# Seven maximum items of unit 1, not two, ahead of unit 0, in an attention and expert block on one Trainium2 core

## What was changed

The tables that place the items are replaced by one list that holds for every unit, in which "i" is an item, "s" the joining of maxima and "t" the turn. The numbers of the uses of `ms` now come from a list of all uses (`place_in_order`); for the old order it gives the numbers of the old formula `u * MI + n`.

```diff
-        AT_START = 2
-        TILES_OF_STEP_0 = [2, 3, 3, 2, 3, 3, 2, 0, 0, 0, 0, 0]
...
+        AT_START, BEFORE_ROWS = 7, 4
+        STEP_USES = ["ii", "ii", "ii", "i", "ii", "ii", "iis", "t", "ii", "ii", "ii", "i"]
+        plan = body_uses(STEP_USES, AT_START, NI)
...
-        WARM = [30, 35, 1, 10, 12, 6]
+        WARM = [30, 35, 1, 4, 2, 6]
...
@@ VectorE, ahead of unit 0
+            dve.wait_ge(parts_written[0][0], 16 * PARTS * 2)
+            dve.wait_ge(s["later_ready"], 1)
             for n in range(AT_START):
                 read_item(1, 1, n)
...
@@ TensorE, ahead of unit 0
-            turn_max(0, 0)
+            turn_max(0, 0, NI)
             pe.wait_ge(stack_loaded[1], stack_count(1, 1))
-            for n in range(AT_START):
+            for n in range(BEFORE_ROWS):
                 score_item(1, 1, n)
-            keep_warm(WARM[4], 0)
+                keep_warm(WARM[4], 0)
             pe.wait_ge(mrow_stored[0], mrow_count(0, 0))
-            pe.wait_ge(s["scores_read"], MI + AT_START)
+            between = list(range(BEFORE_ROWS, AT_START))
             for n in range(LEAD):
                 for h in range(HG):
                     score(0, 0, n, h)
-                    if n or h:
-                        keep_warm(1, 7)
+                    if h % 2 and between:
+                        score_item(1, 1, between.pop(0))
```

More of the change, by code:

```diff
@@ L106, in attention_steps, with body_uses @@
     return [(c, kb, max(0, kb - 4 * c) * P) for c in range(2) for kb in range(4 * c + 4)]
[L109 to L117, removed]
+def body_uses(steps, first, count):
+    done, uses = first, []
+    for step in steps:
+        uses.append([])
+        for what in step:
+            if what == "i":
+                uses[-1].append(("max", 1 + done // count, done % count))
+                done += 1
+            else:
+                uses[-1].append(({"s": "split", "t": "turn"}[what], 1, count))
+    return uses
 def block_program(nc, x, w_projs, router, w_experts, b2, rope_t, consts, masks, out,
@@ L277, in block_program @@
         block = ctx.enter_context(nc.Block())
-        FIRST, TURN = 8, 7
+        FIRST = 8
         LEAD = 2
-        TILES_OF_STEP = [2, 2, 2, 1, 2, 2, 2, 0, 2, 2, 2, 1]
-        plan = plan_items(TILES_OF_STEP, FIRST, TURN)
-        assert sum(map(len, plan)) == NI
-        AT_START = 2
-        TILES_OF_STEP_0 = [2, 3, 3, 2, 3, 3, 2, 0, 0, 0, 0, 0]
-        assert AT_START + sum(TILES_OF_STEP_0[:TURN]) == NI
-        plan_0 = [[(1, AT_START + sum(TILES_OF_STEP_0[:j]) + i) for i in range(n)] if j < TURN else plan[j]
-                  for j, n in enumerate(TILES_OF_STEP_0)]
-        def plan_of(u, j):
-            return (plan_0 if isinstance(u, int) and u == 0 else plan)[j]
+        AT_START, BEFORE_ROWS = 7, 4
+        STEP_USES = ["ii", "ii", "ii", "i", "ii", "ii", "iis", "t", "ii", "ii", "ii", "i"]
+        plan = body_uses(STEP_USES, AT_START, NI)
+        def plan_of(u, j):
+            return [(kind, u + a, n) for kind, a, n in plan[j] if more(u, a)]
+        PROJECTS = {(LAST + 2, 8): 0, (LAST + 2, 10): 1, (LAST + 3, 1): 2}
+        uses = [("max", 0, n) for n in range(NI)] + [("turn", 0, NI)] + [("max", 1, n) for n in range(AT_START)]
+        BEFORE_UNITS = len(uses)
+        for u in range(UNITS):
+            if u == MIDDLE:
+                HALFWAY = len(uses)
+            for j in range(NS):
+                uses += [x for x in plan_of(u, j) if x[0] != "split"]
+                if (u, j) in PROJECTS:
+                    uses.append(("project", PROJECTS[u, j], 0))
+        uses.append(("project", B - 1, 0))
+        assert len(set(uses)) == len(uses) == UNITS * MI + B
+        place_in_order = {x: i for i, x in enumerate(uses)}
         PREPARED = {(2, "k"): 1, (2, "ks"): 1, (2, "v"): 1, (2, "logits"): 1, (3, "q"): 1, (3, "qs"): 1, (3, "k"): 1,
@@ L335, in hides, with hidden_before @@
             return u > 0 and len(subs) == 1 and subs[0][0] // CK == subs[0][1]
+        def hidden_before(u, n):
+            same = [x for x in uses[:place_in_order["max", u, n]]
+                    if x[0] == "max" and hides(x[1], x[2]) and x[2] % 2 == n % 2]
+            return place_in_order[same[-1]] + 1 if same else 0
         def share_of(table, r, i):
@@ L410, in store_max_rows @@
             def store_max_rows(u, par, halves=range(2)):
-                sp.wait_ge(s["scores_read"], (u + 1) * MI)
+                sp.wait_ge(s["scores_read"], place_in_order["turn", u, NI] + 1)
                 for g in halves:
@@ L803, in _ @@
             act.wait_ge(stack_loaded[0], 32 + 12 * 16)
-            act.wait_ge(s["scores_read"], MI)
+            act.wait_ge(s["scores_read"], place_in_order["turn", 0, NI] + 1)
             for n in range(2):
@@ L974, in split_max, with copy_rows @@
                 last.then_inc(s["mneg_ready"], 1)
[L976 to L977 removed]
+            def copy_rows(u, r, _):
+                at = place_in_order["turn", u, NI]
+                dve.wait_ge(s["scores_made"], at + 1)
                 dve.wait_ge(s["mneg_ready"], 2 * u + 2)
@@ L999, in unit @@
                         heads_out(u, HEADS_AT.index(j))
[L1000 to L1006, removed]
+                    for kind, w, n in plan_of(u, j):
+                        {"max": read_item, "split": split_max, "turn": copy_rows}[kind](w, w % 4, n)
                     if u < G:
@@ L1282, in score_item @@
                 hp, subs = ITEMS[n]
-                at = ms[(r * MI + n) % 2]
-                if not (isinstance(u, int) and u * MI + n < 2):
-                    pe.wait_ge(s["scores_read"], u * MI + n - 1)
+                use = place_in_order["max", u, n]
+                at = ms[use % 2]
+                if use >= 2:
+                    pe.wait_ge(s["scores_read"], use - 1)
                 both = len(subs) == 2 and all(qb // CK == c for qb, c, _ in subs)
@@ L1363, in products, with use_maxima @@
                 return last
+            def use_maxima(kind, u, n):
+                {"max": score_item, "turn": turn_max}[kind](u, u % 4, n)
             def unit(u, r):
@@ L1367, in unit @@
                     ahead, n = divmod(j + LEAD, NS)
-                    todo = [(u + a, (r + a) % 4, m) for a, m in plan_of(u, j) if more(u, a)]
+                    todo = [x for x in plan_of(u, j) if x[0] != "split"]
                     if ahead and n == 0 and more(u, 1):
@@ L1381, in unit @@
                                 score(u + ahead, (r + ahead) % 4, n, h)
-                        if todo and j not in HEADS_AT:
-                            score_item(*todo.pop(0))
+                        if todo and todo[0][0] == "max" and j not in HEADS_AT:
+                            use_maxima(*todo.pop(0))
                         if i == 0:
                             first_products(u, r, j)
[L1386 to L1389, removed]
+                    for x in todo:
+                        use_maxima(*x)
                     second_products(r, j)
```

68 lines of the change are left out of this document (35 added, 33 removed).

## The program it belongs to

```python
xn = layernorm(x)                                   # over 128 channels
q, k, v = xn @ Wq.T, xn @ Wk.T, xn @ Wv.T           # 16 heads of 8; q and k rotated (RoPE)
attn = softmax(causal(q k^T / sqrt(8))) v @ Wo.T
probs = softmax(xn @ router_w.T)                    # 8 experts, best 2 kept, weights made to sum to 1
moe = sum over the two of weight * (relu(xn w1^T + b1) w2^T + b2)
out = x + attn + moe
```

## Where the time went without the edit

| | |
|---|---|
| median of three runs | 724.39 us (722.64 to 725.66) |
| span of the profiled execution | 727.7 us (the page gives no other time of that execution) |
| TensorE matmul busy | 687.2 us, 94% |
| VectorE busy | 575.7 us, 79% |
| ScalarE busy | 443.8 us, 61% |
| GpSimd busy | 261.2 us, 36% |
| mean granted TensorE clock | 0.974 |

### One profiled run, no edit

The page is one execution under the profiler, slowest core; times in us unless marked ns, Lnnn a source line. Parts: engine busy times, 40 slices in busy tenths (PEclk is TensorE's granted clock), DMA queues, the critical chain, the costliest instruction groups (busy, mean ns, idle before and its releaser), DMA issues.

```text
span 727.7 us, 18476 instructions
## 1 busy us (share of the span) xinstructions
PE 687.2 (94%) x6054; PEld 395.3 (54%) x6054; DVE 575.7 (79%) x1338; ACT 443.8 (61%) x962; POOL 261.2 (36%) x308
## 2 busy tenths in 40 slices
PE   8799898999999999999999999999999999999996
PEld 3456433434444444444999999974444443444543
DVE  6956758998898898998666666668989989999624
ACT  3354115665776766767666766647767677567470
POOL 2565401205546556563000000004444444454641
PEclk9899979989999999999999999999999999999998
DMA  8499952052662751551422222253515426018034
GB/s 233 117 239 242 228 120 31 4 97 56 120 118 67 149 117 41 90 89 42 112 68 69 69 69 69 68 132 59 79 37 84 67 42 99 21 44 198 24 87 118
DMA packets 64622, 69.36 MB, mean 95 GB/s; under 512 B 9935, under 2 KB 52431, under 8 KB 64491
## 3 DMA queue, kind: packets, MB, share of 16 engines
q1 hardware_dynamic: 60394, 60.07, 37.9%
q0 software_dynamic: 4096, 8.40, 4.5%
q10 hardware_dynamic: 64, 0.02, 0.0%
HBM read 41.11 MB, written 26.67 MB: 93 GB/s over the span
## 4 chain that ended last, share of the span: by engine, by line
PE 27%; DVE 19%; issue 5%; DMA 1%; ACT 1%; SPq 1%; ACTq 0%; DVEq 0%
DVE mx L889 9%; PE bank L1410 8%; PE bank L1428 8%; DVE q_high L881 5%; PE bank L1361 3%; PE bank L1326 2%; PE bank L1454 1%; PE bank L1300 1%; PE bank L1419 1%; DVE xn_all L1028 1%; PE bank L1292 1%; DVE xnT L994 1%; PE bank L1468 1%; DVE mx L881 1%; DMA early<-heads_d 1%
## 5 line engine op out<-in xcount | busy, mean ns | idle before, releaser
L764 ACT ACTIVATE probs<-bank 128x512 f32<-128x512 f32 (+2 forms) x640 | 313.6, 555 | 180.1 <-PE bank L1326 159.9
L889 DVE TENSOR_REDUCE mx<-bank 128x2 f32<-128x1024 f32 (+2 forms) x200 | 219.7, 1129 | 44.2 <-PE bank L1300 34.1
L666 POOL TENSOR_SCALAR_AFFINE_SELECT probs<-probs 128x512 f32<-128x512 f32 x128 | 87.4, 684 | 318.0 <-ACT probs L764 313.8
L1326 PE MATMUL bank<-stack 64*128 64x512 f32 (+3 forms) x768 | 188.6, 426 | 8.6 <-ACT probs L764 6.8
L1361 PE MATMUL bank<-probs,vst 128*32 128x256 f32 (+2 forms) x2560 | 192.0, 374 | 2.5 <-POOL probs L666 1.5
L1326 PEld LDWEIGHTS bank<-stack 64*128 64x128 f32 x768 | 87.1, 185 | 130.6 <-ACT probs L764 72.6
L1292 PE MATMUL bank<-stack 64*128 64x512 f32 (+3 forms) x768 | 148.2, 383 | 4.4 <-DVE mx L881 2.5
L881 DVE CUSTOM_DVE_ANT_0 q_high<-bank,later_s 128x384 bf16<-128x384 f32 (+1 forms) x240 | 134.4, 618 | 3.1 <-PE bank L1292 2.6
L1292 PEld LDWEIGHTS bank<-stack 64*128 64x128 f32 x768 | 74.8, 189 | 44.2 <-issue 16.3
L1361 PEld LDWEIGHTS bank<-probs,vst 128*32 128x32 f32 x2560 | 51.4, 108 | 81.0 <-issue 60.1
L649 POOL DMA_INDIRECT k_high<-slots_out_d,slot x64 | 61.6, 962 | 55.3 <-ACT probs L764 50.2
(11 more groups left out here) (138 smaller groups left out, 471.6 us busy)
## 6 DMA issues: line engine op xcount, KB each, us to landing
stack<-parts_d SPq DMA_DIRECT2D x96, 128.0 KB
slots_in_d<-const_s SPq DMA_DIRECT2D x4, 1152.0 KB, 10.2
tiles_s<-slots_in_d SPq DMA_DIRECT2D x72, 64.0 KB, 1.8
slots_out_d<-k_high SPq DMA_DIRECT2D x72, 64.0 KB, 1.6
early<-in_w_experts SPq DMA_DIRECT2D x8, 514.0 KB
stack<-parts_d SPq DMA_DIRECT2D x64, 64.0 KB
parts_d<-probs SPq DMA_DIRECT2D x8, 512.0 KB, 6.1
heads_d<-xnT SPq DMA_DIRECT2D x124, 18.0 KB
```

The source lines that it names most:

```text
L666: pool.affine_select(out=t, in_=t, compare_op=ALU.is_ge, fill=0.0, base=0, pattern=[[0, HG], [1, P]], channel_multiplier=-1).then_inc(s["d ...
L764: nc.scalar.activation(to, src, ACT.Exp, scale=SCALE).then_inc(s["probs_made"], 1)
L889: v.tensor_reduce(to, src.rearrange("p g (a k) -> p g a k", k=w), AX_X, ALU.max, negate=True).then_inc(s["scores_read"], 1)
L1326: made = mm(st_of(u, n, i)[:, col:col + HALF - q0], kstk[r][g][:, hp, kb * P:(kb + 1) * P], qstk[r][g][:, hp, c * HALF + q0:(c + 1) * HALF ...
```

## Forecast, written ahead of the run

A usual unit was taken as bound by VectorE's reading, TensorE close behind, with VectorE idle just before unit 0. Gains of 1.1 + 1.3 + 4.9 = 7.3 us off 724.4 gave 717.1 us, range 713.0 to 723.0.

## On the chip

Run time went down by 0.96%.

The changed kernel takes 716.91 us (median of four runs, 715.69 to 718.89) beside 724.06 us for the kernel before on the same chip: ratio 0.9904, 95% interval 0.9875 to 0.9932. It is 7 us faster; 717.1 was forecast. Two repeats gave 0.9903 (0.9872 to 0.9933) and 0.9895 (0.9859 to 0.9931). All medians here are over all runs of a kernel, but a run more than 1.5% above the fastest of its kernel is left out of the ratios.

What follows compares the result with a forecast made beforehand.

Steps and rivals of the forecast that it cites:

- Term C: Unit 0 becomes a unit of 13 items like unit 2, 19.02 us instead of 23.96: 4.9 us gained.
- Term B: Eight first scores without throw-away matmuls, bound by three banks, take 3.7 us instead of 5.03: 1.3 us gained.
- Term A: Fewer throw-away matmuls ahead of unit 0's turn: first score at 104.4 instead of 105.50, 1.1 us gained.
- The two new waits: Ahead of VectorE's reads, for a store of q and for the mask; costed at nothing.
- Term D: From unit 1's turn on nothing is moved and the expert stage moves along: 0 gained.
- rival 2: The slow-clock spell at 145, at the change of units, disappears too: 9.9 us gained, 714.5 us; chance 0.25.
- Rival 1: The clock stays low over the front ahead of unit 0: 719.0, or 723.4 if until unit 0 runs; chance 0.20.
- Rival 4: Unit 0 keeps its length, held by ScalarE and three banks, or the gain is lost later: 723; chance 0.07.

Runs made afterwards that it cites:

- front_only: Changed kernel with the new front only, two items ahead of unit 0 and 18 in its steps as before: 724.29 us, ratio 1.0018 to the kernel before.
- same_again: The changed kernel once more, unaltered, as a reference: 717.03 us, ratio 0.9903 to the kernel before.
- before_turn_four: The kernel before with four throw-away matmuls ahead of unit 0's turn instead of ten: 724.58 us, ratio 1.0026.
- five_ahead: Changed kernel with five items of unit 1 ahead of unit 0, so 15 in unit 0's steps: 719.35 us, ratio 0.9957 to the kernel before.
- nine_ahead: Changed kernel with nine items ahead of unit 0, five of them ahead of the rows, 11 in unit 0: 719.17 us, ratio 0.9938.
- three_before_rows: Changed kernel with three items ahead of the wait for unit 0's rows and four among the first scores: 716.52 us, ratio 0.9869.
- turn_after_ten: Changed kernel with ten throw-away matmuls ahead of unit 0's turn, not four: 719.87 us, ratio 0.9922 to the kernel before.
- no_warm: Changed kernel without throw-away matmuls ahead of unit 0's turn and behind the four items: 719.34 us, ratio 0.9937 to the kernel before.
- warm45: Changed kernel with 45 throw-away matmuls, not 35, in the row while the routing is computed: 718.66 us, ratio 0.993 to the kernel before.

## Afterwards

### Why the prediction was right, step by step

*Term C, unit 0* (4.9 forecast): right, and it is the change. It measured 5.8 from step 0 to the turn (23.96 to 18.16). The earlier trace rows of the kernel before held a slow spell of 3.4 us, which its price puts at 1.3; I had named the spell and not taken it off, and without it the gain is 4.5. And unit 0 isn't quite unit 2: its VectorE work from step 0 is 17.36 us, not 18.84, since unit 2's stretch also holds reads and a copy left over from the unit ahead. The dose shows the cause: turn to turn 32.9, 29.7 and 27.9 us with 18, 15 and 13 items at a clock of 0.95 and 0.94, and no further fall with 12 or 11. From step 0 to the turn, which leaves the front out, it is 22.7 (23.96 less the spell, an estimate), then 19.96, 18.21, 18.57 and 18.78 at full clock with 18, 15, 13, 12 and 11 items.

*Term B, the first scores* (1.3 forecast): measured 3.52 us, from 104.33 to 107.85, against 5.03, so 1.5. ScalarE's row without gaps is the step as told. In front_only it shows at equal clock and not in the medians: there no work took the place of the seven throw-away matmuls, and the clock fell.

*Term A, the first turn and the rows* (1.1 forecast): this is the weak step. From the maxima to the first score it was 5.87 before, 4.77 forecast, 4.80 in same_again and 6.27 in the profile after, where a slow spell lay on the items. The time after was right at full clock. But what it was subtracted from, the turn that is 2 us late behind eleven throw-away matmuls, was the low clock of one execution. The step failed where it read 4.1 us for that row as a property of the kernel. At full clock, by my estimate, the eleven end with the maxima, and the 3.9 us from the turn to the first score then put the first score of the kernel before 4.0 us behind them. The changed kernel's 4.8 are 0.8 later, so this term was then a loss and not a gain. In before_turn_four the earlier turn gave nothing. The two new waits ahead of VectorE's reads cost nothing, as reckoned: in the profile after the first read begins at 99.35, right behind the two copies.

*Term D, what follows*: in the profiles unit 1's stretch lost its spell (31.10 to 28.65), as rival 2 said. I can't say how often it is there: of the kernels with 18 items in unit 0, the profiles of before and before_turn_four have it (145 to 152 in both), and front_only's doesn't.

*Rival 1* showed in its milder form: the profile after has a spell in the front (99.8 to 103.2), and those of five_ahead, nine_ahead and three_before_rows have one as long in the same stretch. The forms that last into unit 0 showed in turn_after_ten (from 108.9 to 119.2) and in no_warm, which throws nothing away there; both were still faster than before. *Rival 4* is out: unit 0 did get shorter. What it says of ScalarE and the banks comes true only below 13 items. With 12, TensorE is busy for 17.68 of 18.57 us, and its one wait in unit 0 is for ScalarE (0.3 us) and no longer for VectorE.

So the forecast named the right mechanism, and that it came so near to 717 us is partly luck. At full clock the terms are about -0.8, 1.5 and 4.5, together 5.2 (an estimate) beside the 5.7 us that the runs give at equal clock; the forecast had 7.3. The other 1.4 or so go with the better clock, which the sum put at nothing and the rivals held in both directions. That waits for VectorE help to pull the clock down fits the profiles in part: all three with 18 items have a spell starting at 120 to 125, in the longest of those waits or behind it, and none of the eleven with 15 or fewer has one starting there. But five_ahead has 1.6 us of such waits, one of 1.0, and kept its clock. It wasn't tested by itself, so the cause of the better clock stays open.

### What to carry to other kernels

Look for an engine that idles just ahead of the stretch in which everybody waits for it, and move its work into the idling, among instructions that wait anyway or in the place of throw-away ones. Here all seven items ahead of the rows, with their throw-away matmuls, lost nearly the whole gain. Stop when the wait is gone: here at 13 items. And don't price a row of throw-away matmuls from one execution: read the granted clock over it first, and compare both the time from event to event and the medians of many runs at equal clock. A change can be hidden by its own clock (front_only) or seem to pay for itself with it (the throw-away matmuls that no_warm leaves out).

### What the hardware showed that was not expected

- The slow spells move from run to run. Three profiles of the same changed kernel have them at 75.9 and 99.8, at 77.4 and 333.4, and at 77.7 and 333.7 us, and each has one more that starts at 710.8 to 712.6. Runs of one kernel on one chip spread over 714.28 to 720.29 us, and those of before over 721.35 to 732.17, the slowest with the lowest clock (0.960).
- Outside such spells most units repeat to a few hundredths of a microsecond in 13 of the 14 profiles (turns 28.12 us apart behind the expert stage), but the stretch over the expert stage varies from 169.7 to 172.3 us, with nothing changed in it. In the profile of before the turns are 28.4 apart at a clock of 1.00; why isn't known.
- Half clock can help later on: in the profile after, a spell at 76 us stretched the 35 throw-away matmuls from 7.73 to 9.41 us, and TensorE idled 0.80 us behind them instead of 2.49 and kept its clock, where the profile of before then ran at half clock from 87.4 to 101.0. No_warm is the second case: no spell on the row, 2.50 us of idling, and half clock from 87.1. Of the other profiles turn_after_ten idled 1.17 us there and fell to half clock at 88.4, and the eleven that idled 0.91 or less kept theirs. Lengthening the row on purpose (warm45) took the idling away and gained nothing in the medians.
